# Graph attention: rows dealt to partitions as 4p + i instead of 128i + p

## What was changed

The 512 rows of a graph are dealt to the 128 partitions in another way. Before, partition p held rows p, 128 + p, 256 + p and 384 + p; after, it holds rows 4p to 4p + 3, which lie side by side in memory. Adjacency, residual and output use the new dealing, and bank i of the scores takes the query columns i, i + 4, i + 8, ... as its weights instead of 128 columns in a row.

```diff
-    x_rows = x.rearrange("b (i p) d -> b p i d", p=P)
-    adj_rows = adj.rearrange("b (i p) m -> b p i m", p=P)
-    out_rows = out.rearrange("b (i p) d -> b p i d", p=P)
+    x_rows = x.rearrange("b (p i) d -> b p i d", i=R)
+    adj_rows = adj.rearrange("b (p i) m -> b p i m", i=R)
+    out_rows = out.rearrange("b (p i) d -> b p i d", i=R)
...
             def scores(b, par, half):
                 pe.wait_ge(q_lo, STEPS * b + STEPS)
                 for i in range(R):
-                    product(half[i], q_t, cols(i), x_t[par], s_ps)
+                    product(half[i], q_t, slice(i, None, R), x_t[par], s_ps)
```

## The program it belongs to

```python
Q = x @ Wq
K = x @ Wk
V = x @ Wv
sc = jnp.einsum('bld,bmd->blm', Q, K) * scale      # scale = 1/sqrt(512)
mask = adj == 0
sc = jnp.where(mask, -jnp.inf, sc)
all_inf = jnp.all(mask, axis=-1, keepdims=True)
sc = jnp.where(all_inf, 0.0, sc)
w = jax.nn.softmax(sc, axis=-1)
out = jnp.einsum('blm,bmd->bld', w, V)
y = x + out @ Wo + bo
return layer_norm(y, gamma, beta)
```

## Where the time went without the edit

| | |
|---|---|
| time, median of 3 | 1432.54 us |
| the profiled execution's own time | 1432.64 us |
| its span | 1430.8 us |
| TensorE matmul (PE) busy | 1419.1 us, 99%, 6250 matmuls |
| weight load (PEld) busy | 1174.2 us, 82% |
| VectorE busy | 842.5 us, 59% |
| GpSimd busy | 553.3 us, 39% |
| ScalarE busy | 485.6 us, 34% |
| DMA | 173.02 MB in 82721 packets, mean 121 GB/s |

### Profiler output for the unedited kernel

One profiled execution on the slowest core, in us unless ns is written; L12 is line 12 of the kernel. 1 busy time (PEld: TensorE's weight loads), 2 busy tenths in 40 slices (PEclk: granted clock), 3 DMA queues, 4 the chain that ended last, 5 costly groups with the idle time before them and its releaser, 6 DMA issues.

```text
span 1430.8 us, 17643 instructions
## 1 busy us (share of the span) xinstructions
PE 1419.1 (99%) x6250; PEld 1174.2 (82%) x6250; DVE 842.5 (59%) x1635; ACT 485.6 (34%) x919; POOL 553.3 (39%) x517
## 2 busy tenths in 40 slices
PE   9999999999999999999999999999999999999997
PEld 7888888888888888888888888888888888888886
DVE  5455655656556556556566556565565565665647
ACT  4332343332433323433323333234333234333232
POOL 1113344423344323444233444233443334442325
PEclk9999999999999999999999999999999999999999
DMA  7124432344432344323344323444323443234332
GB/s 286 49 70 148 147 108 72 124 136 147 130 93 94 125 145 147 117 83 108 131 147 146 95 81 124 139 147 119 97 97 126 147 147 115 70 121 134 118 118 89
DMA packets 82721, 173.02 MB, mean 121 GB/s; under 512 B 10640, under 2 KB 10640, under 8 KB 78608
## 3 DMA queue, kind: packets, MB, share of 16 engines
q1 hardware_dynamic: 82176, 172.01, 37.5%
q10 hardware_dynamic: 528, 0.79, 0.2%
HBM read 105.64 MB, written 33.55 MB: 97 GB/s over the span
## 4 chain that ended last, share of the span: by engine, by line
PE 97%; DVE 1%; ACTq 0%; DMA 0%; issue 0%; ACT 0%; DVEq 0%
PE bank L235 24%; PE bank L236 24%; PE bank L234 24%; PE bank L261 8%; PE bank L262 8%; PE bank L260 8%; PE bank L276 1%; PE bank L280 1%; PE bank L281 1%; DVE y L499 0%; DVE stats L504 0%; ACTq L431 0%; DVE y L570 0%; DMA blocks<-in_wkT 0%; DVE q_t_lo L450 0%
## 5 line engine op out<-in xcount | busy, mean ns | idle before, releaser
L614 POOL TENSOR_TENSOR y<-y,bo_bc 128x512 f32<-128x512 f32 x128 | 162.0, 1297 | 677.6 <-DMA y<-in_x 677.6
L341 ACT ACTIVATE probs<-bank,neg_max 128x512 f32<-128x512 f32 x128 | 87.6, 684 | 525.1 <-DVE neg_max L470 525.1
L628 POOL TENSOR_TENSOR y<-y,gamma_bc 128x512 f32<-128x512 f32 x120 | 151.6, 1296 | 123.0 <-ACT y L347 123.0
L234 PE MATMUL bank<-x_t_hi,m_qk_hi 128*128 128x512 f32 x512 | 199.2, 389 | 0.0
L235 PE MATMUL bank<-x_t_lo,m_qk_hi 128*128 128x512 f32 x512 | 199.2, 389 | 0.0
L236 PE MATMUL bank<-x_t_hi,m_qk_lo 128*128 128x512 f32 x512 | 199.2, 389 | 0.0
L234 PE MATMUL bank<-m_vo_hi,x_t_hi 128*128 128x512 f32 x512 | 199.2, 389 | 0.0
L235 PE MATMUL bank<-m_vo_lo,x_t_hi 128*128 128x512 f32 x512 | 199.2, 389 | 0.0
L236 PE MATMUL bank<-m_vo_hi,x_t_lo 128*128 128x512 f32 x512 | 199.2, 389 | 0.0
L234 PE MATMUL bank<-x_t_hi,q_t_hi 128*128 128x512 f32 x512 | 199.2, 389 | 0.0
L235 PE MATMUL bank<-x_t_lo,q_t_hi 128*128 128x512 f32 x512 | 199.2, 389 | 0.0
(11 more groups left out here) (76 smaller groups left out, 2056.4 us busy)
## 6 DMA issues: line engine op xcount, KB each, us to landing
x_t_raw<-in_xT SPq DMA_DIRECT2D x32, 1024.0 KB, 8.4
adj_raw<-in_adj SPq DMA_DIRECT2D x32, 1024.0 KB, 5.6
y<-in_x SPq DMA_DIRECT2D x32, 1024.0 KB, 5.0
p_raw<-blocks SPq DMA_DIRECT2D x504, 64.0 KB, 2.0
out_y<-y SPq DMA_DIRECT2D x30, 1024.0 KB, 10.4
out_y<-y SPq DMA_DIRECT2D x8, 256.0 KB, 2.0
probs<-in_wqT SPq DMA_DIRECT2D x4, 256.0 KB, 4.1
p_raw<-in_wvT SPq DMA_DIRECT2D x4, 256.0 KB, 5.7
```

The source lines that it names most:

```text
L234: pe.matmul(bank[:], a_hi[:, c, a_cols], b_hi[:, c, :], start=(c == 0), stop=False)
L614: pool.tensor_tensor(y[par][:, i, :], y[par][:, i, :], bo_bc[:], ALU.add).then_inc(resid_ready, 1)
L628: pool.tensor_tensor(y[par][:, i, :], y[par][:, i, :], gamma_bc[:], ALU.mult).then_inc(scaled, 1)
```

## Expected

TensorE was taken to bound the kernel, one matmul every 226.4 ns without a gap. Longer DMA runs gain nothing over 1 us and strided loads growing under 38 ns stay hidden, so 1432.5 us, range 1430 to 1458.

## Timing with the edit

The kernel now needs 1.0% more time.

The change took 1447.34 us (median of four runs, 1446.39 to 1448.38) against 1432.53 us: a ratio of 1.0103, 95% interval 1.0091 to 1.0114, so slower by about 1%. The kernel before, the change and one kernel of the experiments have some executions about 1.9 us longer than their others (before 1432.5 and 1434.2, the change 1446.4 and 1448.3, so that the change's median lies between its two pairs and short against short it is 13.9 us); the profiled execution of the change is one of the short ones, 1446.39 us with a span of 1444.6 us.

What follows compares the result with a forecast made beforehand.

Steps and rivals of the forecast that it cites:

- nothing to gain from the longer runs: Adjacency, residual and full-store transfers, 2 KB to 8 KB runs: even halved, TensorE waits for nothing less; nothing over 1 us gained.
- a load of the weights may grow by up to 38 ns and stay hidden: Scores' weight loads: 188 ns, hidden under the previous matmul, pitch 226.4 ns; growth under 38 ns leaves 1432.5 us.
- The forecast's own slower ending: Scores' strided weight loads a quarter longer (235 ns): pitch grows about 9 ns, 14 us, 1446 us; slower by over 0.2%: 0.35.
- the other one, 1518 us: Scores' strided weight loads half longer (282 ns): 1536 x 56 = 86 us, 1518 us; held about as likely as 1446 us.
- The forecast left the end as it was: Start and end of the kernel: first product's weights, xT and four last chunks, 2 KB runs as before, stay unchanged.

## Looking back

### Why the prediction was wrong

The forecast was 1432.5 us, no change, with 1430 to 1458 as its range; the kernel took 1447.34 us, inside the range but slower by 1%. Below, the pitch is the time from one start to the next, and the weight path is the way by which TensorE takes in a matmul's weights.

**The main cause is the stepped weight load of the scores.** With the step of four alone, and every transfer as before, the kernel took 1445.63 us against 1432.54 us; with the new dealing alone, and the weights in a row, 1433.18 us. In the change's trace TensorE has no gap, but in the scores a matmul starts every 234.9 ns instead of 226.7: 1536 x 8.2 ns = 12.6 us of the 13.8 us between the spans. The other three products keep their loads of 188 ns.

**Right: nothing to gain from the longer runs.** TensorE was busy without a gap between 200 and 1200 us, and no transfer held the chain that ended last. The adjacency's load went from 5.6 to 4.9 us, the full store from 10.4 to 10.3, and the time did not follow.

**The step that failed: that a load of the weights may grow by up to 38 ns and stay hidden, at no cost.** The forecast set the length of a load's record, 188 ns, against the pitch of 226.4 ns and called the difference slack. Its condition was not met: the record grew by 122 ns, to 310. And the rule itself fails both ways. At a step of two the load's record grew by 5 ns only, and the kernel still took 1442.95 us, with a pitch of 233.3 ns. At a step of four the record is 84 ns over the old pitch; by the same rule the kernel would be about 1536 x 84 ns = 129 us slower, where it was 15. In the change, records of 310 ns start every 235 ns, so they overlap each other and show neither how long the weight path is kept nor what a matmul pays.

**The forecast's own slower ending came within 1.5 us, 1446 us, but by luck.** The place was right, the stepped load of the scores' weights; the sum was not. It took a load of 235 ns and a pitch that follows the record. The load is 310 ns, and the pitch of 234.9 ns does not follow it. The range holds the result because it takes in this ending; it leaves out the other one, 1518 us, which the forecast held about as likely.

**What the runs put in its place.** Two things, both from the step. First, beside a matmul of 512 columns a stepped load costs 7 to 8 ns even when its record is short: 128 weights at a step of two, or only 64 at a step of four, have loads of 193 ns and a pitch of 233.3 ns; a step of three has 235.1 ns. So shortening the load would not have saved the change: with 64 weight columns, a load of 193 ns and half of the rows left out the kernel still took 1443.60 us. Second, the weight path: with 256 columns streamed instead of 512, loads start every 175.6 ns at a step of three and 233.3 ns at four, against 120.0 ns in a row. The 233.3 ns exceed the 226.7 ns of a matmul of 512 columns, so at a step of four this bound alone would account for 6.6 of the 8.2 ns. It is not needed for them: the step of three, whose load keeps the path for 175.6 ns only (with 256 columns), pays 8.4 ns.

**Open.** How the two costs combine at a step of four is not separated. What makes the first cost is not known either. With 256 columns it is not seen (119.8 ns at a step of two, 120.0 in a row), but it may be hidden there: 120.0 ns are 6.6 ns more than half of 226.7, and if the weight path sets them, a matmul may grow by that much without a trace.

**A small part missed: the end.** The forecast left the end as it was, because the last stores keep 2 KB runs. Their rows now lie 8 KB apart in the output, and such a store of 256 KB takes 2.5 us where it took 2.0, with the new dealing alone too. From the last matmul's start to the end it is 10.24 us after the change and 10.23 with the new dealing alone, against 9.57 before and 9.66 with the step alone. That 0.7 us is in line with the 0.6 us by which the new dealing alone lies above the kernel before, a difference within its interval (0.9994 to 1.0013).

### What to carry to other kernels

Where TensorE runs without a gap, a layout that makes the weights of a matmul stepped is paid on every matmul, here 7 to 8 ns of 227 at steps of two to four. With shorter matmuls it can cost much more: at 256 columns the pitch went from 120.0 to 175.6 ns at a step of three and to 233.3 ns at four. What longer DMA runs bring is worth nothing as long as no transfer is waited for. Where rows are dealt with a step, keep the step out of the weights. Read the pitch from the starts of consecutive loads or matmuls: the length of a record and "hidden under the previous matmul" do not give the slack.

### What was not expected of the hardware

The length of a stepped load's record did not go with its columns: 193 ns for 128 weights at a step of two and for 64 at a step of four alike, 252 ns for 128 at a step of three, 310 ns at four. These touch 64, 64, 96 and 128 pieces of 16 bytes, so from 64 pieces on it is about 58 ns for each 32; the time for which the weight path is kept rises by the same 58 ns from a step of three to four (175.6 to 233.3 ns). The Trainium skill, in "SBUF — State Buffer", section "Door 1: The DMA port swizzle", says that the memory has lines of 16 bytes, that at least two accesses to a line are needed for full bandwidth, and that each crossing to a new line costs something. These loads fit lines of 16 bytes (193 ns for 64 pieces either way), but they would fit a cost by the length of the span as well. A step of two has two elements to a line, and by this case's runs it is still not free beside 512 streamed columns: the pitch rose from 226.7 to 233.3 ns. With 256 columns it stayed at 119.8 ns.

A step in the weights changed the pitch although the load was almost as short as before (193 against 188 ns); this was seen with 512 columns and not with 256, where it may be hidden. And stores with the same 2 KB runs took 2.5 us instead of 2.0 when their rows lay 8 KB apart.
